# Attention and routed experts on one core: all units of the first batch ahead of the second's, six of them early, the second LayerNorm in halves

## The chip, the core and the metric

The kernel runs on one core of a Trainium2 chip. Five engines each work through a list of their own in order: TensorE (PE; its weight loads are shown apart as PEld), VectorE (DVE), ScalarE (ACT), GpSimd (POOL) and SyncE (SP), which only starts transfers. They meet at semaphores: an instruction waits at its place in the list, and all behind it on that engine waits too. The metric is the device time of one execution in microseconds (us).

## What is computed

Two batches of 512 tokens with 128 features go through cross-attention to 32 context keys (16 heads of 8) and then through a mixture of 32 experts, of which each token uses 6, with one shared expert.

```python
x = x + xattn(layernorm(x), ctx)                 # 16 heads, 32 keys per batch
xf = layernorm(x)
scores = sigmoid(xf @ gate_weight.T)             # 32 experts in 8 groups of 4
# the 4 best groups, in them the 6 best experts; their scores / sum * 2.5
routed = sum_e combine[:, e] * (silu(xf @ gu[e, :64].T) * (xf @ gu[e, 64:].T)) @ dn[e].T
x = x + routed + (silu(xf @ sg.T) * (xf @ su.T)) @ sd.T
```

## The kernel before

Features or expert rows lie on the 128 partitions and the 512 tokens of a batch on the columns of one PSUM bank. Two experts of 64 rows make a pair; pair 0 is the shared expert and pairs 1 to 16 are routed, so each batch has 17 **units** and there are 34 in all, numbered in the order in which they are worked. To keep float32 accuracy, each factor of a matrix product is split into a rounded high part and the remainder as low part, and one product is three matmuls (high by high, low by high, high by low), which accumulate (`wide`, L873, L874, L877). The last matmul is held until the low part is there.

One unit takes these steps:

- PE: three matmuls **gate**(n) and three **up**(n), each into its own bank.
- ACT: **silu**(n) of the gate bank into `act_g` (L492).
- DVE: **gated**(n), `act_g` times the up bank, into `gu`, which lies in the space of the raw weights (L751). For units that are worked ahead of the router, ACT copies the up bank out first (L498) and POOL multiplies (L401).
- DVE: **weighted**(n), `gu` times the routing weight of each token, into `h` (L772). The weights stand in a PSUM bank, put there by one matmul (**spread**, L1007), or in SBUF (`routes`), put there by a transfer that copies one row over 64 partitions.
- ACT: **high**(n), `h` rounded into `h_hi`, which in the trace is `q_hi` (L509). POOL: **low**(n), the remainder, `q_lo` in the trace (L393).
- PE: three matmuls **down**(n), added to the batch's result bank.

`act_g`, `h`, `h_hi`, `h_lo` and the gate and up banks exist twice, so that silu(n) waits for gated(n-2) and gate(n) for silu(n-2).

The order of every engine's list is written out by hand. Before the units stand the attention of both batches, interleaved, and on ACT and DVE or POOL the splitting of the 17 weight pairs (`w_hi` on ACT, L485; `w_lo` on DVE for six pairs, L737, and on POOL for eleven, L416). The second LayerNorm's reciprocal deviation is a power on POOL (L408). Then come units 0 to 5 of the first batch, whose router runs on DVE meanwhile (`route_groups`, `route_experts`, `route_weights`, `route_parts`), six units of the second batch with its router between them, and from unit 12 on the two batches in turn. From unit 16 on the lists of the three engines read, for each unit:

```python
silu(n); high_part(n - 1, ...)          # ACT
gated(n, ...); weighted_late(n, ...)    # DVE
gate(n); up(n); down(n - 2)             # PE
```

so that ACT's high part is always that of the unit before the one whose silu stands ahead of it. SP moves x and the weights in, then the routing rows of both batches out to DRAM at once and 18 transfers of 256 KB back.

Of the kernel before, what the change touches and what calls it, by code (L numbers as in the profile page):

```python
# [22 lines left out]
F32 = mybir.dt.float32  # L23
# [7 lines left out]
B = 2  # L31
# [13 lines left out]
W_PAIR = W_GU + W_D  # L45
K = 6
SPREAD_BY_DMA = PAIRS + 1 - (K + 2)
LATE_CUT = 11
GU_ROW0_OVER = K * 512 // W_PAIR - K
WARM = 9  # L50
UNITS = B * (PAIRS + 1)
AHEAD = B * K


SPREAD_BEHIND = [(AHEAD - 3, AHEAD - 2), (AHEAD - 1, AHEAD), (AHEAD + 1, AHEAD + 2), (AHEAD + 3,)]
PARTS = 3
W_CUTS = [0, 3, K, 11, PAIRS + 1]
# [5 lines left out]
SMALL = [("ctx4T", B * P), ("wk", P), ("wv", P), ("wq", P), ("wo", P), ("bq", 1), ("bk", 1),  # L63
         ("bv", P), ("bo", P), ("gate", EXPERTS), ("ebias", EXPERTS)]
# [10 lines left out]
SMALL_AT, SMALL_W = columns(SMALL)  # L75


def xattn_moe(nc, x_tok, small_in, weights_in, route_rows, out_t):
    ctx = ExitStack()
    with ctx:  # L80
# [9 lines left out]
        routes = sb("routes", [P, SPREAD_BY_DMA * T])  # L90
# [83 lines left out]
        act_g = [sb(f"act_g{b}", [P, SEQ]) for b in range(B)]  # L174
        gu = [raw_w[:, n * SEQ:(n + 1) * SEQ] for n in range(AHEAD)]
        h = [sb(f"h{b}", [P, SEQ]) for b in range(B)]
        h_hi = [q_hi[:, b * SEQ:(b + 1) * SEQ] for b in range(B)]
        h_lo = [q_lo[:, b * SEQ:(b + 1) * SEQ] for b in range(B)]
# [9 lines left out]
        x_in = [sem(f"x_in{b}") for b in range(B)]  # L188
        small_in_s = sem("small_in")
        w_in = [sem(f"w_in{n}") for n in range(len(W_CUTS) - 1)]  # L190
        rows_out = sem("rows_out")
        routes_in = [sem(f"routes_in{s}") for s in range(2)]
# [9 lines left out]
        xb_ready = sem("xb_ready")  # L202
        pool_step = sem("pool_step")
        kblk_lo_ready = sem("kblk_lo_ready")
        vext_ready = sem("vext_ready")
        h_lo_ready = sem("h_lo_ready")
        rstd_ready = sem("rstd_ready")
        gu_row0_ready = sem("gu_row0_ready")

        std_ready = sem("std_ready")  # L210
        smax_t_ready = sem("smax_t_ready")
        w_hi_ready = sem("w_hi_ready")
        k_hi_ready = sem("k_hi_ready")
        table = sem("table")
        xn_hi_ready = sem("xn_hi_ready")
        q_hi_ready = sem("q_hi_ready")
        probs_ready = sem("probs_ready")
        att_t_ready = sem("att_t_ready")
        yn_hi_ready = sem("yn_hi_ready")
        sigmoid_ready = sem("sigmoid_ready")  # L220
        comb_t_ready = sem("comb_t_ready")
        comb_rows_ready = sem("comb_rows_ready")
        silu_ready = sem("silu_ready")
        up_read = sem("up_read")
        h_hi_ready = sem("h_hi_ready")

        vec_step = sem("vec_step")
        kv_read = sem("kv_read")
        small_hi_ready = sem("small_hi_ready")
        var_ready = sem("var_ready")  # L230
        xn_ready = sem("xn_ready")
        xn_lo_ready = sem("xn_lo_ready")
        q_lo_ready = sem("q_lo_ready")
        smax_ready = sem("smax_ready")
        kblk_hi_ready = sem("kblk_hi_ready")
        w_lo_ready = sem("w_lo_ready")
        att_ready = sem("att_ready")
        y_ready = sem("y_ready")
        yn_ready = sem("yn_ready")
        yn_lo_ready = sem("yn_lo_ready")  # L240
# [3 lines left out]
        late_lo_ready = sem("late_lo_ready")  # L244
        result_ready = [sem(f"result_ready{b}") for b in range(B)]

        kv_done = sem("kv_done")
        xn_t_done = sem("xn_t_done")
        q_done = sem("q_done")
        score_done = sem("score_done")  # L250
        smax_t_done = sem("smax_t_done")
        score_t_done = sem("score_t_done")
        av_done = sem("av_done")
        att_t_done = sem("att_t_done")
        proj_done = sem("proj_done")
        yn_t_done = sem("yn_t_done")
        logits_done = sem("logits_done")
        score_back = sem("score_back")
        comb_t_done = sem("comb_t_done")
        comb_rows_done = sem("comb_rows_done")  # L260
# [5 lines left out]
        def gated_up_to(n):  # L266

            return (gu_row0_ready, n + 1) if isinstance(n, int) and n < K else (gu_ready, n - K + 1)

        def routed_up_to(n):  # L270

            return None if n in (0, K) else n if n < K else n - 1
# [7 lines left out]

        def keys_of(keys, b):

            return keys[:, b * KEYS:(b + 1) * KEYS].bitcast(F32).unsqueeze(1).broadcast_to([P, HEADS, KEYS])

        def router_scores(b):

            return bank[6 + b][:, SEQ // 2:SEQ // 2 + TPB * EXPERTS].rearrange("p (t e) -> p t e", t=TPB)
# [6 lines left out]
        @block.sync  # L294
        def _(sp):
            for b in range(B):
                sp.dma_start(row(x, b), x_tok[:, b * SEQ:(b + 1) * SEQ]).then_inc(x_in[b], 16)
# [5 lines left out]
            sp.wait_ge(comb_rows_ready, B)  # L303
            sp.dma_start(route_rows[:, :], comb_rows[:]).then_inc(rows_out, 16)
            sp.wait_ge(rows_out, 16)
            for n in range(SPREAD_BY_DMA):
                if n >= 2:
                    sp.wait_ge(routes_in[n % 2], 2 * 16 * (n // 2))
                for j in range(2):
                    expert = (K + 1 + n) * 2 + j  # L310
                    sp.dma_start(routes[j * INTER:(j + 1) * INTER, n * T:(n + 1) * T],
                                 route_rows[expert:expert + 1, :].broadcast_to([INTER, T])
                                 ).then_inc(routes_in[n % 2], 16)
            for b in range(B):
                sp.wait_ge(result_ready[b], 1)
                sp.dma_start(out_t[:, b * SEQ:(b + 1) * SEQ], row(result, b)).then_inc(out_done, 16)
            sp.wait_ge(out_done, 16 * B)

        @block.gpsimd
        def _(pool):  # L320
            steps = [0]

            def step(ins):
# [26 lines left out]
                                    channel_multiplier=1).then_inc(neg_pick_set, 1)  # L350

            pool.wait_ge(heads_set, 1)
            pool.wait_ge(k_hi_ready, 1)
            for b in range(B):
                nc.gpsimd.tensor_tensor(kblk_hi[:, b], keys_of(k_hi, b), head_mask(),
                                        ALU.mult).then_inc(kblk_hi_ready, 1)
            pool.wait_ge(kv_read, 1)
            for b in range(B):
                nc.gpsimd.tensor_tensor(kblk_lo[:, b], keys_of(k_lo, b), head_mask(),
                                        ALU.mult).then_inc(kblk_lo_ready, 1)  # L360

            pool.wait_ge(kv_read, 2)
            for b in range(B):
# [3 lines left out]
                                        ALU.mult).then_inc(vext_ready, 1)  # L367
                nc.gpsimd.tensor_copy(v_ext[:, b, :, HPG * HD:VE_W],
                                      local_head[:, :, 0].unsqueeze(1).broadcast_to([P, HG, HPG])
                                      ).then_inc(vext_ready, 1)  # L370

            pool.wait_ge(small_in_s, 16)
            for b in range(B):
# [833 lines left out]
```

## Time and profile before

| | us |
|---|---|
| median of three runs (140.52 to 150.67) | 141.3 |
| profiled execution, its own time | 141.3 |
| its span, first to last instruction | 139.6 |
| PE busy | 122.1 (88%) |
| DVE busy | 99.4 (71%) |
| POOL busy | 81.6 (58%) |
| ACT busy | 72.6 (52%) |
| mean granted PE clock, share of full speed | 0.974 |

The profiled execution has the median's time, and 1.7 us of it lie outside the span. A timeline row gives the start from the span's begin, the length, the engine, the line, what is written from what, and in brackets the idle time before it with what ended it. A matmul row's length holds its way through the array, and matmuls follow one another faster than that: the step from start to start is what one costs.

### The profile page before, as it was taken

To read this page: it belongs to the slowest core of one execution; us is meant where nothing else is said; L and a number is where in the kernel's file an instruction comes from. 1 tells how busy PE (TensorE), PEld (TensorE's weight loads), DVE (VectorE), ACT (ScalarE), POOL (GpSimd) and SP (SyncE) were. 2 spreads that over 40 slices of the span, in tenths; PEclk is the share of its full clock that TensorE was granted. 3 is DMA by queue.
4 is the path that set the end of the run, shared out by engine and by line. 5 is a ranking of instruction groups with operands and counts; after the bars stand their busy time and mean duration, and the time that the engine had idled before them with its cause. 6 is when DMAs were issued, how large, how long until landed. Compare 5 with 4: busy or idle time off the path is not lost. (4 is left out here: it accounts for less than half of the span.)

```text
span 139.6 us, 1755 instructions
## 1 busy us (share of the span) xinstructions
PE 122.1 (88%) x541; PEld 84.3 (60%) x541; DVE 99.4 (71%) x225; ACT 72.6 (52%) x129; POOL 81.6 (58%) x88
## 2 busy tenths in 40 slices
PE   5739899999999692899778999999989898989991
PEld 2225355966977571565445767776868686868840
DVE  0499975626599989348998266647979898989790
ACT  4005665657968631878333855545455555555601
POOL 6365994058696677318533378856666666666620
PEclk9986999999999999689999999999999999999999
DMA  4998000000000000000000148988850000000003
GB/s 104 386 435 344 0 0 0 0 7 0 0 0 0 2 2 0 5 0 0 0 0 0 40 134 189 249 195 245 201 144 0 0 0 5 0 0 2 0 0 150
DMA packets 2793, 9.91 MB, mean 71 GB/s; under 512 B 448, under 2 KB 448, under 8 KB 2656
## 3 DMA queue, kind: packets, MB, share of 16 engines
q1 hardware_dynamic: 2640, 9.24, 21.6%
q10 hardware_dynamic: 144, 0.56, 1.2%
q8 instruction: 4, 0.07, 0.2%
q14 instruction: 5, 0.04, 0.1%
HBM read 9.14 MB, written 0.66 MB: 70 GB/s over the span
## 5 line engine op out<-in xcount | busy, mean ns | idle before, releaser
L393 POOL TENSOR_TENSOR q_lo<-h,q_hi 128x512 fp32r<-128x512 f32 x30 | 42.0, 1411 | 26.1 <-ACT q_hi L509 26.0
L492 ACT ACTIVATE act_g<-bank 128x512 f32<-128x512 f32 x34 | 20.1, 596 | 25.4 <-PE bank L877 24.5
L873 PE MATMUL bank<-yn_hi,w_hi 128*128 128x512 f32 x68 | 28.9, 426 | 1.8 <-DVE raw_w L751 1.7
L877 PE MATMUL bank<-yn_lo,w_hi 128*128 128x512 f32 x68 | 27.3, 401 | 0.0
L874 PE MATMUL bank<-yn_hi,w_lo 128*128 128x512 f32 x68 | 27.2, 400 | 0.0
L751 DVE TENSOR_TENSOR raw_w<-bank,act_g 128x512 f32<-128x512 f32 x28 | 19.2, 687 | 9.7 <-PE bank L877 9.3
L772 DVE TENSOR_TENSOR h<-routes,raw_w 128x512 f32<-128x512 f32 x18 | 22.8, 1267 | 2.1 <-POOL q_lo L393 0.7
L509 ACT ACTIVATE q_hi<-h 128x512 fp32r<-128x512 f32 x30 | 18.9, 630 | 10.2 <-DVE h L772 9.9
L873 PEld LDWEIGHTS bank<-yn_hi,w_hi 128*128 128x128 f32 x68 | 13.0, 191 | 5.7 <-DVE raw_w L751 2.9
L416 POOL TENSOR_TENSOR w_lo<-raw_w,w_hi 128x384 fp32r<-128x384 f32 (+1 forms) x11 | 11.1, 1038 | 8.2 <-ACT w_hi L485 6.9
L877 PE MATMUL bank<-q_lo,w_hi 128*128 128x512 f32 x32 | 13.3, 416 | 2.0 <-POOL q_lo L393 2.0
L877 PEld LDWEIGHTS bank<-yn_lo,w_hi 128*128 128x128 f32 x68 | 12.9, 190 | 3.1
L772 DVE TENSOR_TENSOR h<-bank,raw_w 128x512 f32<-128x512 f32 x14 | 9.6, 686 | 7.1 <-PE bank L1007 6.7
L874 PEld LDWEIGHTS bank<-yn_hi,w_lo 128*128 128x128 f32 x68 | 13.0, 190 | 2.6
L873 PE MATMUL bank<-q_hi,w_hi 128*128 128x512 f32 x32 | 14.3, 447 | 0.0
L874 PE MATMUL bank<-q_hi,w_lo 128*128 128x512 f32 x32 | 12.5, 390 | 0.0
L401 POOL TENSOR_TENSOR raw_w<-raw_w,act_g 128x512 f32<-128x512 f32 x6 | 7.7, 1288 | 5.0 <-ACT raw_w L498 4.3
L877 PEld LDWEIGHTS bank<-q_lo,w_hi 128*128 128x128 f32 x32 | 6.0, 188 | 5.5 <-POOL q_lo L393 4.5
L477 ACT ACT_TABLE_LOAD x6 | 7.7, 1283 | 1.3 <-PEq L1199 1.2
L485 ACT ACTIVATE w_hi<-raw_w 128x384 fp32r<-128x384 f32 (+1 forms) x17 | 8.0, 507 | 0.0
L939 PEld LDWEIGHTS bank<-v_ext,routes 128*128 128x128 f32 x64 | 7.7, 192 | 0.1
L939 PE MATMUL bank<-v_ext,routes 128*128 128x36 f32 x64 | 7.6, 272 | 0.0
(137 smaller groups left out, 185.0 us busy)
## 6 DMA issues: line engine op xcount, KB each, us to landing
routes<-route_rows_dram SPq DMA_DIRECT2D x18, 256.0 KB, 4.1
raw_w<-weights_dram SPq DMA_DIRECT2D x2, 576.0 KB, 6.5
raw_w<-weights_dram SPq DMA_DIRECT2D x1, 1152.0 KB, 11.0
raw_w<-weights_dram SPq DMA_DIRECT2D x1, 960.0 KB, 8.8
small<-small_dram ACTq DMA_DIRECT2D x1, 545.0 KB, 4.8
routes<-x_tok_dram SPq DMA_DIRECT2D x2, 256.0 KB, 4.8
out_t_dram<-att_t SPq DMA_DIRECT2D x2, 256.0 KB, 2.0
route_rows_dram<-comb_rows SPq DMA_DIRECT2D x1, 128.0 KB, 2.0
```

The lines of the kernel that those rows point to most:

```text
L393: nc.gpsimd.tensor_tensor(h_lo[j][:], (src or h[j])[:], h_hi[j][:].bitcast(F32), ALU.subtract).then_inc(h_lo_ready, 1)
L401: nc.gpsimd.tensor_tensor(gu[n][:], gu[n][:], act_g[n % 2][:], ALU.mult).then_inc(gu_row0_ready, 1)
L416: nc.gpsimd.tensor_tensor(w_lo[pair][:], raw_w[:, pair * W_PAIR:pair * W_PAIR + n], w_hi[pair][:].bitcast(F32), ALU.subtract).then_inc(lat ...
L485: nc.scalar.activation(w_hi[pair][:], raw_w[:, at:at + split_width(pair)], ACT.Copy).then_inc(w_hi_ready, 1)
L492: nc.scalar.activation(act_g[j][:], bank[2 + b][:], ACT.Silu).then_inc(silu_ready, 1)
L509: nc.scalar.activation(h_hi[j][:], src[:], ACT.Copy).then_inc(h_hi_ready, 1)
L751: nc.vector.tensor_tensor(gu[at][:], bank[4 + b][:], act_g[j][:], ALU.mult).then_inc(gu_ready, 1)
L772: nc.vector.tensor_tensor(h[j][:], route, gu[at][:], ALU.mult).then_inc(h_ready, 1)
L873: nc.tensor.matmul(out, lhs_t[0], rhs[0], start=start, stop=False)
L874: nc.tensor.matmul(out, lhs_t[1], rhs[0], start=False, stop=False)
L877: return nc.tensor.matmul(out, lhs_t[0], rhs[1], start=False, stop=stop)
L939: last = nc.tensor.matmul((bank[2 + b] if t < 2 else bank[b])[:, at:at + VE_W], probs[:, b, g, t * P:(t + 1) * P], v_ext[:, b, g], start=T ...
```

## The change

The units are renumbered: 0 to 16 are the first batch's, 17 to 33 the second's (33 is its shared pair). The first batch's attention stands in front on all engines, and the second's fills in between. In detail:

- `small` comes in two parts, both on SP, between the two parts of x. Two of the four tiles of the first LayerNorm go to ACT, and all tiles of the second LayerNorm do, with `nmr` (minus mean times reciprocal deviation) as an added step on DVE; the first batch's second LayerNorm is done in two halves of 256 tokens.
- All 17 `w_lo` are made on POOL. Eight stand ahead of the first batch's power, six behind it, then gated(1), low(0) and the rest. `w_hi` 8 to 16 on ACT stand behind the first batch's LayerNorm.
- down(0) stands right behind gate(2) on PE, ahead of the second batch's projection. On DVE the second batch's residual stands ahead of `route_experts` of the first.
- Only units 1 to 5 are spread by a matmul; 27 transfers of 256 KB bring the other routing weights, eleven behind the first batch's rows and sixteen behind the second's.
- The residual is put into the result banks by four transposes instead of four float32 matmuls.
- From unit 7 on, each step's ACT and DVE list follow `DOWN_AFTER` (which downs stand behind up(n) on PE). Three downs are single float32 matmuls without a split (units 16, 32, 33; before two were), and the last unit's product, matmul, copy and store are cut in halves.

```diff
-W_CUTS = [0, 3, K, 11, PAIRS + 1]
+W_CUTS = [0, 3, 6, 11, PAIRS + 1]
+RAW_DOWN = (PAIRS, UNITS - B, UNITS - 1)
+DOWN_AFTER = {n: (n - 2,) for n in range(15, UNITS)}
+DOWN_AFTER.update({7: (1,), 8: (2, 3), 9: (4,), 10: (5, 6), 11: (7,), 12: (8, 9), 13: (10,), 14: (11, 12)})
...
+            for n in range(K + 1, UNITS):
+                first, *second = [m for m in DOWN_AFTER.get(n + 1, ()) if m not in RAW_DOWN] or [None]
+                if first is not None:
+                    high_part(first)
+                if n == K + 2:
+                    load_table(ACT.Sigmoid)
+                    sigmoid(1)
+                    load_table(ACT.Silu)
+                silu(n)
+                for m in second:
+                    high_part(m)
...
+            for n in range(K + 1, UNITS):
+                for m in DOWN_AFTER.get(n + 1, (UNITS - B,)):
+                    weighted(m)
+                if n < UNITS - 1:
+                    gated(n)
+                if n == 9:
+                    route_groups(1)
+                if n == 10:
+                    route_experts(1)
+                if n == 11:
+                    route_weights(1)
```

The first place is ACT's list between the first batch's router logits (`score_t`) and the first high part (`q_hi`). Before:

```order
L467 ACTIVATE score_t<-bank6 32x512
L477 ACT_TABLE_LOAD
L477 ACTIVATE act_scratch<-eps_col 128x1
L485 ACTIVATE w_hi16<-raw_w 128x256
L492 ACTIVATE act_g0<-bank2 128x512
L451 ACTIVATE att_t<-bank3 128x512
L498 ACTIVATE raw_w<-bank4 128x512
L492 ACTIVATE act_g1<-bank2 128x512
L498 ACTIVATE raw_w<-bank5 128x512
```

Now:

```order
L573 ACTIVATE score_t<-bank7 32x512
L531 ACT_TABLE_LOAD
L531 ACTIVATE act_scratch<-eps_col 128x1
L582 ACTIVATE w_hi10<-raw_w 128x384
L589 ACTIVATE act_g0<-bank2 128x512
L582 ACTIVATE w_hi11<-raw_w 128x384
L589 ACTIVATE act_g1<-bank4 128x512
L606 ACTIVATE q_hi<-raw_w 128x512
L595 ACTIVATE raw_w<-bank3 128x512
L582 ACTIVATE w_hi12<-raw_w 128x384
L582 ACTIVATE w_hi13<-raw_w 128x384
```

Only one weight pair was left to round at this place; now seven are, and they stand between the first units' work.

The second place is POOL's list around its first low part (`q_lo`). Before:

```order
L416 TENSOR_TENSOR w_lo16<-raw_w,w_hi16 128x256
L401 TENSOR_TENSOR raw_w<-raw_w,act_g0 128x512
L401 TENSOR_TENSOR raw_w<-raw_w,act_g1 128x512
L407 TENSOR_SCALAR var_eps<-mv2 128x4
L408 TENSOR_TENSOR rstd2<-var_eps,minus_half 128x4
L401 TENSOR_TENSOR raw_w<-raw_w,act_g0 128x512
L393 TENSOR_TENSOR q_lo<-raw_w,q_hi 128x512
```

Now:

```order
L456 TENSOR_TENSOR w_lo12<-raw_w,w_hi12 128x384
L456 TENSOR_TENSOR w_lo13<-raw_w,w_hi13 128x384
L471 TENSOR_TENSOR raw_w<-raw_w,act_g1 128x512
L477 TENSOR_TENSOR q_lo<-raw_w,q_hi 128x512
L456 TENSOR_TENSOR w_lo14<-raw_w,w_hi14 128x384
L471 TENSOR_TENSOR raw_w<-raw_w,act_g0 128x512
L456 TENSOR_TENSOR w_lo15<-raw_w,w_hi15 128x384
```

The weights were all split ahead of the units; now the unit work stands behind and between them.

The third place is the end of ACT's list, where the buffer numbers tell the units apart: `act_g1` and `h1` belong to odd units, `act_g0` and `h0` to even ones. Before:

```order
L492 ACTIVATE act_g1<-bank3 128x512
L509 ACTIVATE q_hi<-h0 128x512
L492 ACTIVATE act_g0<-bank2 128x512
L509 ACTIVATE q_hi<-h1 128x512
L492 ACTIVATE act_g1<-bank3 128x512
L596 ACTIVATE att_t<-bank1 128x512
```

Now:

```order
L589 ACTIVATE act_g1<-bank4 128x512
L606 ACTIVATE q_hi<-h1 128x512
L589 ACTIVATE act_g0<-bank2 128x512
L589 ACTIVATE act_g1<-bank4 128x512
L690 ACTIVATE att_t<-bank1 128x256 x2
```

Before, behind silu(31) stood high(30) and behind silu(32) high(31); now high(31) stands behind silu(31) and ahead of silu(32). It is so in every step from unit 7 on.

## Rows read from the trace of the kernel before

**Rows 1.** Busy time by stretch: start:end, length, then busy us (x instructions) of each engine.

```profile
core 0: us, PE busy (x) PEld busy (x) DVE busy (x) ACT busy (x) POOL busy (x), PEclk, DMA share, GB/s
0.00:41.29 41.29, 35.97 (x177) 23.00 (x177) 25.97 (x70) 22.43 (x43) 25.76 (x46) 0.96 0.28 108
41.29:64.66 23.37, 18.98 (x88) 12.97 (x86) 17.65 (x73) 14.76 (x27) 13.12 (x13) 0.93 0.01 1
64.66:92.94 28.28, 25.85 (x114) 17.91 (x114) 19.19 (x44) 14.20 (x25) 17.17 (x14) 1.00 0.37 92
92.94:134.61 41.67, 39.71 (x165) 30.12 (x163) 35.34 (x38) 20.66 (x35) 25.57 (x18) 1.00 0.21 55
134.61:139.60 4.99, 1.61 (x4) 0.30 (x2) 1.29 (x2) 0.60 (x1) 0.00 (x0) 0.95 0.28 105
```

**Rows 2.** Timeline to the first expert: start, us, engine, line, out<-in, idle before.

```profile
12.17 2.05 POOL L359 TENSOR_TENSOR kblk_lo<-k_lo,head_of_row 128x512 fp32r<-128x512 f32 x2 [2.58 <-DVE k_lo L793]
...
22.63 0.10 POOL L419 MEMSET minus_half<- 128x4 f32 x1
...
35.33 1.05 POOL L408 TENSOR_TENSOR rstd<-var_eps,minus_half 128x4 f32<-128x4 f32 x1
...
38.39 0.60 ACT L451 ACTIVATE yn_hi<-bank 128x512 fp32r<-128x512 f32 x1
```

**Rows 3.** Timeline: what ACT's and POOL's preparing work takes.

```profile
27.48 0.92 ACT L485 ACTIVATE w_hi<-raw_w 128x384 fp32r<-128x384 f32 x2
...
62.14 1.28 ACT L477 ACT_TABLE_LOAD   x1
...
63.54 1.07 ACT L492 ACTIVATE act_g<-bank 128x512 f32<-128x512 f32 x2
...
31.57 3.10 POOL L416 TENSOR_TENSOR w_lo<-raw_w,w_hi 128x384 fp32r<-128x384 f32 x3 [1.45 <-ACT w_hi L485]
...
44.93 2.58 POOL L401 TENSOR_TENSOR raw_w<-raw_w,act_g 128x512 f32<-128x512 f32 x2 [1.14 <-ACT raw_w L498]
```

**Rows 4.** Timeline of DVE in the first batch's router.

```profile
44.75 0.18 DVE L701 TENSOR_SCALAR g_sel<-g_mark 128x32 f32<-128x32 f32 x1
...
47.70 0.68 DVE L675 TENSOR_TENSOR routes<-bank,routes 128x512 f32<-128x512 f32 x1
...
50.65 0.29 DVE L722 TENSOR_TENSOR comb<-chosen,ch_rec 128x128 f32<-128x128 f32 x1
```

**Rows 5.** Timeline of the links between DVE, ACT and POOL in an expert unit.

```profile
84.05 0.68 DVE L772 TENSOR_TENSOR h<-bank,raw_w 128x512 f32<-128x512 f32 x1
...
84.77 0.63 ACT L509 ACTIVATE q_hi<-h 128x512 fp32r<-128x512 f32 x1 [1.39 <-DVE h L772]
85.30 0.58 ACT L492 ACTIVATE act_g<-bank 128x512 f32<-128x512 f32 x1
...
106.24 0.69 DVE L751 TENSOR_TENSOR raw_w<-bank,act_g 128x512 f32<-128x512 f32 x1 [0.23 <-PE bank L877]
107.02 1.60 DVE L772 TENSOR_TENSOR h<-routes,raw_w 128x512 f32<-128x512 f32 x1
...
109.32 0.69 DVE L772 TENSOR_TENSOR h<-routes,raw_w 128x512 f32<-128x512 f32 x1
...
106.76 1.32 POOL L393 TENSOR_TENSOR q_lo<-h,q_hi 128x512 fp32r<-128x512 f32 x1 [1.29 <-ACT q_hi L509]
```

**Rows 6.** Timeline of PE in the late units, around one down matmul.

```profile
110.17 0.39 PE L873 MATMUL bank<-q_hi,w_hi 128*128 128x512 f32 x1
110.40 0.39 PE L874 MATMUL bank<-q_hi,w_lo 128*128 128x512 f32 x1
111.23 0.50 PE L877 MATMUL bank<-q_lo,w_hi 128*128 128x512 f32 x1 [0.44 <-POOL q_lo L393]
```

**Rows 7.** Busy time of one stretch; the last figures are granted clock, DMA share, GB/s.

```profile
57.00:60.40 3.40, 3.40 (x11) 1.87 (x9) 0.27 (x1) 2.42 (x5) 1.28 (x1) 0.52 0.02 5
```

**Rows 8.** Timeline of ACT at the end.

```profile
136.52 0.60 ACT L596 ACTIVATE att_t<-bank 128x512 f32<-128x512 f32 x1 [3.92 <-PE bank L1164]
```

More of the change, by code:

```diff
@@ L173, in xattn_moe @@
         w_lo = [sb(f"w_lo{p}", [P, split_width(p)], F32R) for p in range(PAIRS + 1)]
[L174 to L178, printed above, removed]
-        result = att_t
+        nmr = sb("nmr", [P, B * TPB])
+        nmr2 = sb("nmr2", [P, B * TPB])
@@ L565, in _ @@
+            silu(4)
+            up_out(4)
+            high_weights(16)
+            rows(0)
+            normalise_again(1, range(TPB), 1)
+            silu(5)
+            evacuate(comb_t[:, 0:SEQ], router_bank[0][:].bitcast(BF16)[0:PARTS * EXPERTS, 0:SEQ],
                      comb_t_done, 1, comb_t_ready)
-            up_out(4)
-            load_table(ACT.Sigmoid)
-            sigmoid(1)
             up_out(5)
-            split_high(1)
-            load_table(ACT.Silu)
-            silu(5, 0, 1)
@@ L868, in _, with high @@
+            dve.wait_ge(h_ready, UNITS - 1 - RING)
+            for half in range(2):
+                cols = slice(half * 2 * P, (half + 1) * 2 * P)
+                nc.vector.tensor_tensor(gu(UNITS - 1)[:, cols], up_bank[(UNITS - 1) % 2][:, cols],
+                                        act_g[(UNITS - 1) % 2][:, cols], ALU.mult).then_inc(last_gu_ready, 1)
         @block.tensor
         def _(pe):
-            def wide(out, lhs_t, rhs, low=None, start=True, stop=True):
+            def high(out, lhs_t, rhs, start=True):
@@ L945, in project @@
[L945 to L955 removed]
+                    pe.wait_ge(q_hi_ready[b], 1)
@@ new lines, in up @@
+            def up(n):
+                b, pair = unit(n)
+                if n == 0:
+                    pe.wait_ge(probs_ready[1], 4)
+                elif n == 1:
+                    pe.wait_ge(yn_lo_ready[0], 2)
+                elif ahead(n - 2):
+                    pe.wait_ge(up_read, n - 2)
+                else:
+                    pe.wait_ge(*gated_at(n - 2))
+                operands = weights_of(pair, slice(P, 2 * P)), (row(yn_hi, b), row(yn_lo, b))
+                high(up_bank[n % 2][:], *operands)
+                low(up_bank[n % 2][:], *operands).then_inc(up_done, 1)
@@ new lines, in _ @@
+            gate(2)
+            down(0)
+            project(1, 0, 4, 1)
+            up(2)
+            gate_up(3)
+            gate_up(4)
+            turn_rows(0)
+            gate_up(5)
+            turn_parts()
+            gate(6)
+            turn_yn(1, 0, 4)
+            up(6)
+            spread(1)
+            logits(1)
+            inject(1)
+            gate(7)
+            spread(2)
+            up(7)
+            spread(3)
+            down(1)
+            gate(8)
+            spread(4)
```

1203 lines of the change are left out of this document (638 added, 565 removed).

## Prediction

> **What bounds the kernel now.** I began with the busy time by stretch, cut where the expert work changes its order [rows 1]. The first expert's gate product starts at 41.29 us, unit 7's at 64.66, the first one that has a unit of each batch on either side (unit 16) at 92.94, and the last product at 134.61. PE is busy for 36.0 of 41.3, 19.0 of 23.4, 25.9 of 28.3 and 39.7 of 41.7 us. So PE is near its limit in the last two stretches, and the first two hold waits.
>
> In the front, timelines tell what the first gate waits for: not PE, though its share is high, but POOL's power, which ends at 36.38, and the normalising behind it (`yn_hi` ends at 38.99) [rows 2]. POOL gets there through its own setup list, which idles 2.58 us at `kblk_lo` and ends at 22.73, and through five `w_lo`. In the late units one product costs 0.23 us, the step from 110.17 to 110.40 [rows 6], and a unit has nine: 2.1 us. From 92.94 on there are 18 units in 41.67 us, 2.32 each, so waits make up only about 0.2 of a unit [rows 1]; one of them is the third down product's, 0.44 us for POOL's low part [rows 6].
>
> The chain from unit to unit is read from the links in one unit [rows 5]: weighted 0.69 us on DVE when nothing else runs, high 0.54 to the next start on ACT, silu 0.58, gated 0.69 on DVE. In the present order these rest on work two units back: silu(n) stands ahead of high(n-1), so a turn of that loop of some 2.6 us serves two units and PE stays the bound.
>
> **The change, part by part. Front.** On POOL `kblk_lo`'s 2.58 us of idle should go, since `k_lo` on DVE now stands ahead of the second batch's statistics, and the setup list then ends at about 20.2. Eight `w_lo` of 1.03 us (three took 3.10 [rows 3]) now stand ahead of the power where five stood: 28.4. Two powers of halves at 1.05 each, if their size doesn't matter: 30.5. From the power's end to `yn_hi`'s end are 2.6 us now; for the second half alone I take 2.3 and then 0.7 to the gate, since the logits no longer stand ahead of it with their own wait: **33.5 instead of 41.3**, a gain of 7.8. Its bounds are 32 and 35: powers of a half could cost 0.5, and ACT, which now also normalises, could be behind by the four exponentials of the second batch (0.6 each, as one ACT pass over 512 columns [rows 2]).
>
> **First gate to unit 7's gate.** Here I expect the gain to be given back. From `yn_hi`'s end at 32.8 ACT's list reads (order above): switch to Sigmoid 1.40 us (a load's start to the next work, 62.14 to 63.54 [rows 3]), two `w_hi` 0.92, sigmoid 0.6, switch to Silu 1.40, `w_hi` 0.46, silu(0) 0.54, `w_hi` 0.46, silu(1) 0.54, high(0) 0.6, up_out(1) 0.55, `w_hi`12 and 13 0.92: 8.4, to 41.2. Only then can POOL finish `w_lo`13 (42.8), gated(1), 1.29 of [rows 3] (44.1), and low(0), 1.3 (45.4). PE has done the first two products of down(0) at about 40.2, and its third waits **5.2 us**. Behind it on PE are queued the second batch's projection, up(2) and all later; behind that projection on DVE its residual, and behind that, by the new order, `route_experts(0)`.
>
> So: projection done at 47.0 (1.2 us of it for the lower clock that I expect after such a wait: the granted clock was 0.52 in 57.00 to 60.40 [rows 7], in a stage in which PE idled 4.4 us [rows 1]). DVE needs 6.2 us from there for residual, experts and weights (44.75 to 50.94 [rows 4], with the residual between): the first batch's weights at 53.2. POOL meanwhile does `w_lo`14 (whose `w_hi` comes at about 49.3), gated(2), `w_lo`15, gated(3), a short `w_lo`16, gated(4): 55.9, and the second batch's power: 57.0. Normalising, transposes and `yn_hi` behind silu(5) and the other ACT work: 60.7; logits, residual transposes: **gate(7) at 62.5**. That is 29.0 us for what takes 23.4 now. Bounds: 26 (the w_hi overlap more than I think) and 32.
>
> **The loop.** From unit 7 on each step reads high(n-1), silu(n) on ACT and weighted(n-1), gated(n) on DVE. Then weighted(n) cannot start before gated(n), which waits for silu(n), which stands behind high(n-1), which waits for weighted(n-1). One turn now serves one unit: weighted 0.69 + 0.04 to ACT, high 0.54, silu 0.58 + 0.04 to DVE, gated 0.69 + 0.09 for semaphores and start: **2.69 us**, against PE's 2.1. While units 7 to 14 catch up two downs in some steps, the lists still make the same circle, because both engines work in order. The weighted product took 1.60 us while POOL read SBUF beside it and 0.69 alone [rows 5]; in the loop POOL's low(n-1), 1.3 long, starts when high(n-1) ends and is over when weighted(n) starts (0.6 + 0.7 later), so I take 0.69 there. Bounds: 2.50 without the handing over, 2.9 if 0.2 of that contention stays.
>
> Units 7 to 14: 8 turns, 21.5; the second batch's router is 6.0 more on DVE within the circle (3.0 groups and experts as [rows 4] twice over); ACT's Sigmoid, with a switch before and behind it, is 3.4: 30.9, and gate(15) is at 93.5. PE would need 21.4 alone. Bounds 28 and 33, as router steps may fall into DVE's own idle.
>
> Units 15 to 33: gated(15) follows its gate by 2.4 (three gate, three up products, silu), then 17 turns of 2.69, less 1.15 because unit 16 has no high part: gated(32) at 93.5 + 2.4 + 45.7 - 1.1 = 140.5. Nine spreads fewer on PE (9 x 0.23 = 2.1) and transposes for residual products lie under the loop's waits and gain nothing. The 27 transfers of 256 KB where 18 were: DMA share is 0.37 and 0.21 in these stretches [rows 1], so with half as much again it stays well below full; nothing.
>
> **Tail.** weighted, high, low and down of unit 32, unit 33's product in halves, two half copies and stores. From the end of the last copy (137.12) to the span's end are 2.5 us now [rows 8], which stay; with 4.3 ahead of them the tail from gated(32) on is 6.8. Span 147.3. The profiled execution has 1.7 us outside its span and the median's own time: **149.0 us, 5% slower**.
>
> **Two rules beside the rows.** The row shows 1.40 us from a table load's start to the next instruction, with nothing between [rows 3]. The Trainium skill, "ScalarE: Activation LUTs", section "What ACT_TABLE_LOAD costs", gives 1283 ns for the load and about 1380 ns more for a drain, 2.66 us for a switch. By it the four switches on the path would add 4 x 1.26 = 5 us to the sum, 154. The load's length agrees (1.28); no drain shows in these rows, and the measurement decides, so the sum goes without it.
>
> **Rivals.**
> *The clock drops in the loop.* PE idles 0.6 of each 2.69 us. The granted clock was 1.00 in the stretch 64.66 to 92.94 with 2.4 us idle in all [rows 1], and 0.52 in the stage with long waits [rows 7], the lower of its two levels, 1.2 instead of 2.4 GHz. Were it lower for half of the late units, nine products would take 2.1/0.52 = 4.0 there, 1.3 more than the loop: 19 x 0.5 x 1.3 = 12, about **161**. For it: more idle than in any late stretch now. Against: each idle is short. (The Trainium skill, "TensorE: Matmul & The Clock Gate", section "A second HAM failure mode: psum-queue depth-cycling", tells of small idle gaps between groups of products that make the clock go to and fro; the late rows here, with gaps of 0.4, keep 1.00.) Chance 0.07.
> *The middle stall stays away.* If `w_hi`8 to 13 are done earlier (ACT waits for transposes less than I think), low(0) is early, the wait of 5.2 us falls away and what follows it: 149.0 - 5.3 = **143.7**. Against: these seven stand behind the LayerNorm in ACT's list. Chance 0.17.
> *The loop doesn't bind; the other side.* If links overlap (high starting while weighted drains, gated while silu drains), so that a turn comes under some 2.25 us, PE's nine products and their rest set the pace. At 2.1 a unit the 19 late units give 19 x 0.59 = 11.2 less: **137.8**, faster than before. For it: PE has fewer products in all and starts 7.8 us earlier. Against: each link's row is read with its start after the other's end [rows 5]; at 2.25 or more the gain does not reach 2%. Chance 0.10.
>
> **How the numbers follow.** The forecast case has 0.66, with its own range of 144 to 155 (stage bounds of 3 us each, 0.2 a turn over 25 turns, not all on one side). About 2% is what a measurement of this kernel can tell: 138.5 to 144.1 us. Faster is the third rival, 0.10; within 2% the second, 0.17; slower is forecast and clock, 0.73. The range from 140 to 156 takes in the forecast and the second rival and leaves out 0.17.
>
> **What would show it.** A first gate at 32 to 35 us; the third down(0) product with 4 to 6 us of idle ahead of it, ended by POOL's `q_lo`; gate(7) at 60 to 65; from gate(15) on, steps between gates of 2.6 to 2.8 us, ACT's silu mostly released by DVE through `q_hi` rather than by PE, and PE idle by 0.5 us a unit at a granted clock near 1.00. Steps of 2.1 to 2.3 us between gates would make the prediction wrong; so would a clock well under 1.

## The result, and the profile after

The changed kernel takes 223.2 us (221.8 to 224.3, four runs) beside 141.1 for the kernel before: 1.584 times as long, 95% interval 1.577 to 1.591. The forecast was 149, with a range of 140 to 156. The sign was right and the size was wrong by 74 us, so something stands in the time that is in no term of the sum and in no rival. Some executions of any kernel fall into a slower state of the chip: a time below with a range is the median of all executions, and ratios and differences between kernels are taken from the executions outside that state (157.1 us for the split kernel below).

The profiled execution of after has a span of 221.6 us. Its busy time, cut at the first gate product, unit 7's, unit 15's and unit 33's (the same columns as [rows 1]; the last figures are the granted clock, the DMA share and GB/s):

```profile
0.00:45.24 45.24, 41.18 (x161) 28.18 (x162) 19.02 (x60) 22.57 (x47) 24.84 (x46) 0.80 0.26 98
45.24:74.39 29.15, 20.84 (x95) 15.40 (x93) 14.25 (x57) 16.18 (x34) 17.26 (x17) 0.83 0.03 8
74.39:111.35 36.96, 27.18 (x99) 16.85 (x97) 16.87 (x53) 14.63 (x25) 16.27 (x13) 0.93 0.13 51
111.35:206.97 95.62, 63.94 (x162) 38.01 (x161) 24.82 (x36) 19.94 (x36) 21.80 (x17) 0.77 0.14 53
```

Against the forecast of 33.5, 29.0, 31.0 and some 47 us, the second stretch came out as worked out (29.15), the first is 11.7 us longer, the third 6 and the fourth nearly 49. In the fourth, 18 units take 5.3 us each, and no engine is busy for more than 67% of it. The page's chain of waits and its row of DMA issues (transfer, queue, count, KB each) tell what runs in it:

```profile
DMA 40%; SPq 28%; PE 20%; DVE 4%; ACT 3%; POOL 2%; issue 1%; DVEq 0%
...
DMA  6950000000000111111111101111111111111201
...
routes<-route_rows_dram SPq DMA_DIRECT2D x27, 256.0 KB
```

The first line gives shares of the span on the chain that ended last: 68% of it is DMA and the queue that feeds it. The second is the DMA share in tenths, 40 slices: from the fourteenth slice nearly to the end it is 1. In the stretches above it is 0.13 to 0.14 and 51 to 53 GB/s, and 0.13 is 2 of 16 engines. The same two views of the kernel before, whose 18 transfers are as large:

```profile
DMA  4998000000000000000000148988850000000003
...
routes<-route_rows_dram SPq DMA_DIRECT2D x18, 256.0 KB, 4.1
```

There the slices read 8 and 9 while the routing weights come, and a transfer lands 4.1 us after its issue with others beside it. In the changed kernel they come one by one, and the DVE timeline of the late units has their pace:

```profile
151.57 0.69 DVE L870 TENSOR_TENSOR h<-routes,raw_w 128x512 f32<-128x512 f32 x1 [2.55 <-DMA routes<-route_rows_dram]
153.45 0.69 DVE L850 TENSOR_TENSOR raw_w<-bank,act_g 128x512 f32<-128x512 f32 x1 [1.18 <-ACT act_g L589]
156.69 0.69 DVE L870 TENSOR_TENSOR h<-routes,raw_w 128x512 f32<-128x512 f32 x1 [2.56 <-DMA routes<-route_rows_dram]
```

Weighted waits for its transfer in each unit, from one to the next 5.12 us: 256 KB in 5.12 us are 51 GB/s. The 27 transfers take 27 x 5.12 = 138 us one behind the other. The first is issued at 69.30 and the second batch's sixteen from 128.58 on, and so the last cannot land much before 210, whatever the engines do; weighted(32) waits for it until 213.94.

What changed in a transfer is its shape, not its size. Before, one transfer copied one row over 64 partitions; now one copies a pair's two rows, each over 64:

```python
# before: outermost dimension 64
route_rows[expert:expert + 1, :].broadcast_to([INTER, T])
# after: outermost dimension 2
route_rows[2 * (pair - 1):2 * pair, b * SEQ:(b + 1) * SEQ].unsqueeze(1).broadcast_to([2, INTER, SEQ])
```

The Trainium skill, "DMA: Bandwidth & Descriptors", section "Why a DMA increments its semaphore by 16 and not by 1", states that a transfer is split over the largest number of engines, up to 16, that divides the slowest dimension (sizes of 1 not counted) of both its access patterns. The traces agree: share 0.13 here, with a slowest dimension of 2, and slices of 8 and 9 tenths in the kernel before, where it is 64.

### The profile page after: what moved, and what is told of

It is laid out like the page before. It is cut to its first block, busy times and chain, and to the rows that moved or that the text cites. A ratio compares the mean times of both kernels' runs of the same rounds, so it can differ in the third digit from the quotient of the medians.

```text
span 221.6 us, 1760 instructions
## 1 busy us (share of the span) xinstructions
PE 160.4 (72%) x526; PEld 102.3 (46%) x526; DVE 77.7 (35%) x211; ACT 75.6 (34%) x145; POOL 81.5 (37%) x92
## 4 chain that ended last, share of the span: by engine, by line
DMA 40%; SPq 28%; PE 20%; DVE 4%; ACT 3%; POOL 2%; issue 1%; DVEq 0%
DMA routes<-route_rows_dram 31%; SPq L373 27%; DMA route_rows_dram<-comb_rows 7%; PE bank L1036 4%; PE bank L951 2%; DMA small<-small_dram 2%; PE bank L947 2%; PE bank L948 2%; PE bank L1021 2%; PE bank L956 1%; PE bank L1052 1%; PE bank L979 1%; PE bank L1162 1%; PE bank L1176 1%; PE bank L1308 1%
## 5 line engine op out<-in xcount | busy, mean ns | idle before, releaser
L477 POOL TENSOR_TENSOR q_lo<-h,q_hi 128x512 fp32r<-128x512 f32 x30 | 38.4, 1284 | 97.8 <-ACT q_hi L606 97.8
L870 DVE TENSOR_TENSOR h<-routes,raw_w 128x512 f32<-128x512 f32 x27 | 18.6, 690 | 63.1 <-DMA routes<-route_rows_dram 63.1
L947 PE MATMUL bank<-q_hi,w_hi 128*128 128x512 f32 x31 | 16.7, 539 | 29.4 <-ACT q_hi L606 29.4
L947 PE MATMUL bank<-yn_hi,w_hi 128*128 128x512 f32 x68 | 34.9, 513 | 1.6 <-ACT act_g L589 1.6
L948 PE MATMUL bank<-yn_hi,w_lo 128*128 128x512 f32 x68 | 33.3, 489 | 0.0
L951 PE MATMUL bank<-yn_lo,w_hi 128*128 128x512 f32 x68 | 32.8, 483 | 0.0
L951 PE MATMUL bank<-q_lo,w_hi 128*128 128x512 f32 x31 | 18.2, 588 | 15.4 <-POOL q_lo L477 14.8
L947 PEld LDWEIGHTS bank<-q_hi,w_hi 128*128 128x128 f32 x31 | 6.6, 213 | 40.6 <-ACT q_hi L606 40.3
L456 POOL TENSOR_TENSOR w_lo<-raw_w,w_hi 128x384 fp32r<-128x384 f32 (+1 forms) x17 | 16.6, 997 | 20.1 <-ACT w_hi L582 20.1
L951 PEld LDWEIGHTS bank<-q_lo,w_hi 128*128 128x128 f32 x31 | 6.9, 222 | 29.1 <-POOL q_lo L477 28.9
L951 PEld LDWEIGHTS bank<-yn_lo,w_hi 128*128 128x128 f32 x68 | 16.7, 245 | 4.4
L1036 PEld LDWEIGHTS bank<-v_ext,routes 128*128 128x128 f32 x64 | 11.8, 268 | 1.4 <-issue 1.0
L1036 PE MATMUL bank<-v_ext,routes 128*128 128x36 f32 x64 | 11.6, 340 | 0.0
L1176 PE MATMUL bank<-warm 128*128 128x512 bf16 x18 | 7.5, 558 | 1.4 <-POOL warm L403 1.4
```

The source lines that it names most:

```text
L456: nc.gpsimd.tensor_tensor(w_lo[pair][:], raw_w[:, pair * W_PAIR:pair * W_PAIR + n], w_hi[pair][:].bitcast(F32), ALU.subtract).then_inc(w_l ...
L477: nc.gpsimd.tensor_tensor(h_lo[i % 2], product_of(n), h_hi[i % 2].bitcast(F32), ALU.subtract).then_inc(h_lo_ready, 1)
L870: nc.vector.tensor_tensor(h[n % 2][:], route, gu(n), ALU.mult).then_inc(h_ready, 1)
L947: nc.tensor.matmul(out, lhs_t[0], rhs[0], start=start, stop=False)
L948: nc.tensor.matmul(out, lhs_t[1], rhs[0], start=False, stop=False)
L951: return nc.tensor.matmul(out, lhs_t[0], rhs[1], start=False, stop=stop)
```

## The experiments

Two kinds of runs follow: those that tell the transfers from the rest, and those that test the steps of the prediction on a kernel whose transfers are mended. "The split kernel" is the changed one with that mending alone.

### The transfers: one row each, in either kernel

```diff
-                sp.dma_start(slot(s), route_rows[2 * (pair - 1):2 * pair, b * SEQ:(b + 1) * SEQ]
-                             .unsqueeze(1).broadcast_to([2, INTER, SEQ])).then_inc(ready, 16)
+                for j in range(2):
+                    expert = 2 * (pair - 1) + j
+                    sp.dma_start(routes[j * INTER:(j + 1) * INTER, s * SEQ:(s + 1) * SEQ],
+                                 route_rows[expert:expert + 1, b * SEQ:(b + 1) * SEQ].broadcast_to([INTER, SEQ])
+                                 ).then_inc(ready, 16)
... (DVE's waits for a pair count to 32 instead of 16)
```

> The changed kernel with one edit: each of the 27 transfers of a pair's routing weights (outermost dimension: its 2 rows) becomes two transfers of one row each, spread over 64 partitions. Bytes and order stay. Theory 'two engines': the pair's form keeps a transfer on 2 of the 16 DMA engines (256 KB in 5.1 us at 51 GB/s, DMA share 0.13 = 2/16), so the split one lands in 2 to 4 us at a DMA share of 0.5 or more, DVE no longer waits for it, steps between gates fall from 5.1 us to 2.1 to 2.8, and the time falls to 144 to 163 us (gate(7) at 74.4 as measured, plus 84.8 by the prediction's loop = a span of 159; 69 if PE's 2.1 us a unit binds). Rival 'bytes or rows': what is slow is reading one DRAM row of 2 KB 64 times; then the pace stays at 5 us a unit and the time at 210 to 224.

Measured: 158.4 us (157.1 to 161.0), 1.120 of before (1.110 to 1.131). DVE waits for no routing weights any more. The other direction, in the kernel before:

```diff
-                for j in range(2):
-                    expert = (K + 1 + n) * 2 + j
-                    sp.dma_start(routes[j * INTER:(j + 1) * INTER, n * T:(n + 1) * T],
-                                 route_rows[expert:expert + 1, :].broadcast_to([INTER, T])
...
+                expert = (K + 1 + n) * 2
+                sp.dma_start(routes[:, n * T:(n + 1) * T],
+                             route_rows[expert:expert + 2, :].unsqueeze(1).broadcast_to([2, INTER, T])
... (the waits count one transfer a pair instead of two)
```

> The kernel before with one edit: its 18 transfers (one row of 4 KB to 64 partitions each) become 9 transfers of two rows each (outermost dimension 2). Theory 'two engines': 512 KB at 51 GB/s are 10.2 us a pair of units; nine from 80.7 on end at 173, and the time rises from 141 to about 180 us. Rival 'bytes or rows': nothing changes, 141.

Measured: 182.7 us in one run, where 180 was expected. Its row of issues and the wait behind it (total us, times, longest), then the split kernel's row:

```profile
routes<-route_rows_dram SPq DMA_DIRECT2D x9, 512.0 KB
...
DVE h L771 <- DMA routes<-route_rows_dram: 54.7, 8, 8.0
```

```profile
routes<-route_rows_dram SPq DMA_DIRECT2D x54, 128.0 KB, 2.9
```

The bytes are the same in each pair of kernels; the slow form costs 66 us in one and 42 in the other, so it is the form. The rival (reading one row 64 times is what is slow) falls, since the split kernel reads its rows as often.

### The loop of high, silu, gated and weighted

In the split kernel ACT's order is put back from unit 14 on:

```diff
-                if first is not None:
+                if first is not None and n < 14:
                     high_part(first)
...
                 silu(n)
+                if first is not None and n >= 14:
+                    high_part(first)
```

> As the split kernel, and on ACT from unit 14 on silu(n) stands ahead of high(n-1) again. Theory 'loop' (weighted, high, silu, gated one behind the other, 2.69 us a unit): steps between gates fall to 2.1 to 2.3 us and the time is 8 to 11 us under the split kernel's. Rival 'PE sets the pace': steps are 2.1 to 2.3 us in the split kernel already, and the time is the same within 2 us.

Measured: 151.5 us (149.8 to 154.8), about 6 less than the split kernel, where 8 to 11 were expected. And the kernel before with the changed order, in its loop from unit 16 on:

```diff
-                silu(n, 0, 0)
                 high_part(n - 1, 1, weighted=n - 2)
-                silu(n + 1, 1, 1)
+                silu(n, 0, 0)
                 if n + 1 < UNITS - 1:
                     high_part(n, 0, weighted=n - 1)
+                silu(n + 1, 1, 1)
```

> The kernel before with one edit: in ACT's list from unit 16 on high(n-1) stands ahead of silu(n), as in the changed kernel. Theory 'loop': the steps between gates there grow from 2.32 to the 2.60 us that the split kernel shows, 18 units give 5 us, time 145 to 147. Rival 'PE sets the pace': 140.8, nothing changes.

Measured: 146.2 us (145.5 to 147.1), 1.039 of before (1.034 to 1.044). So the order costs 5 to 6 us in either kernel. The late units, first with the changed order (the split kernel with warm products, below: from unit 15's gate to unit 33's, which take 45.53 us in the split kernel too), then with the order put back (the same units), then before with the changed order (from unit 16's gate to unit 32's) and before as it is (the same units):

```profile
98.49:144.02 45.53, 41.93 (x162) 28.97 (x161) 24.80 (x37) 19.98 (x36) 22.05 (x17) 1.00 0.30 99
```

```profile
100.89:142.43 41.54, 39.38 (x162) 29.75 (x161) 35.72 (x39) 21.70 (x37) 24.89 (x18) 1.00 0.33 108
```

```profile
92.26:133.65 41.39, 37.16 (x145) 25.85 (x144) 21.92 (x32) 16.78 (x30) 20.11 (x16) 1.00 0.21 56
```

```profile
92.94:129.69 36.75, 34.79 (x145) 26.64 (x144) 31.21 (x33) 18.43 (x32) 22.48 (x16) 1.00 0.23 62
```

45.53 and 41.54 us for 18 units are 2.53 and 2.31 each; 41.39 and 36.75 for 16 are 2.59 and 2.30. One turn of the circle in the first of these, DVE and then ACT:

```profile
129.77 0.69 DVE L853 TENSOR_TENSOR raw_w<-bank,act_g 128x512 f32<-128x512 f32 x1 [1.18 <-ACT act_g L592]
130.50 0.69 DVE L873 TENSOR_TENSOR h<-routes,raw_w 128x512 f32<-128x512 f32 x1
132.37 0.69 DVE L853 TENSOR_TENSOR raw_w<-bank,act_g 128x512 f32<-128x512 f32 x1 [1.19 <-ACT act_g L592]
```

```profile
131.22 0.63 ACT L609 ACTIVATE q_hi<-h 128x512 fp32r<-128x512 f32 x1 [1.48 <-DVE h L873]
131.76 0.58 ACT L592 ACTIVATE act_g<-bank 128x512 f32<-128x512 f32 x1
```

Gated at 129.77, weighted at 130.50, high at 131.22, silu at 131.76, the next gated at 132.37: 0.73 + 0.72 + 0.54 + 0.61 = 2.60 us, each waiting for the one before it. The granted clock is 1.00 throughout, though PE idles 3.6 us in the stretch, a little in each unit.

With silu ahead, DVE becomes busier for the same work (35.72 instead of 24.80 us). The timeline has the reason:

```profile
124.21 1.61 DVE L875 TENSOR_TENSOR h<-routes,raw_w 128x512 f32<-128x512 f32 x1
125.74 0.68 DVE L855 TENSOR_TENSOR raw_w<-bank,act_g 128x512 f32<-128x512 f32 x1
126.45 0.69 DVE L875 TENSOR_TENSOR h<-routes,raw_w 128x512 f32<-128x512 f32 x1
```

```profile
123.97 1.30 POOL L480 TENSOR_TENSOR q_lo<-h,q_hi 128x512 fp32r<-128x512 f32 x1 [1.29 <-ACT q_hi L609]
```

Two of three weighted products (both operands in SBUF) take 1.4 to 1.7 us, those that begin while POOL's low part runs, as in [rows 5]; the others take 0.69. The Trainium skill, "SBUF — State Buffer", section "Who interferes with whom", states that a DVE instruction with two inputs in SBUF contends with a GpSimd instruction that reads SBUF, and calls the port pair that they share an exclusive lock; the rows agree. The changed order avoids this meeting and is slower all the same: what it saves on DVE is less than what its circle costs.

### The clock in the front

Three bf16 products without use stand ahead of the second batch's query product:

```diff
             for t in range(TPB):
                 turn_max(0, t)
+            keep_warm(bank[1], 3)
             query_high(1)
```

> As the split kernel, and three more bf16 products without use (512 columns, 0.23 us each) on PE ahead of the second batch's query product at about 17 us. In the changed kernel the granted clock falls to 0.50 at 20.5 us, though PE has been busy nearly without a gap, and stays there until 34.7; PE is busy throughout, so at full clock that work takes 7 us less. Theory 'what PE did before 20.5 us was too little for the clock': it stays at 1.00 until 35 us, the first gate comes 4 to 7 us earlier and the time is 3 to 7 us under the split kernel's. Rival 'the fall comes whatever is put there': same clock, first gate 0 to 1 us later, time 0 to 1 us more.

Measured: 153.9 us (153.3 to 156.0), 3.4 less than the split kernel. The front in the changed kernel, then with the three products, then with four more at 33 us:

```profile
0.00:20.00 20.00, 16.68 (x62) 9.53 (x62) 10.39 (x36) 10.64 (x22) 15.51 (x36) 1.00 0.59 221
20.00:34.00 14.00, 14.00 (x54) 11.00 (x53) 4.91 (x9) 4.69 (x11) 7.71 (x8) 0.53 0.00 1
34.00:41.00 7.00, 6.56 (x34) 4.46 (x34) 2.88 (x14) 3.81 (x8) 1.42 (x2) 0.97 0.00 1
```

```profile
20.00:34.00 14.00, 13.24 (x76) 9.73 (x75) 7.14 (x23) 7.72 (x17) 9.16 (x10) 0.99 0.01 2
34.00:41.00 7.00, 7.00 (x28) 6.06 (x29) 0.85 (x2) 5.30 (x10) 1.92 (x2) 0.53 0.00 0
```

```profile
20.00:34.00 14.00, 13.68 (x78) 9.86 (x78) 6.95 (x22) 7.34 (x16) 8.91 (x10) 1.00 0.01 2
34.00:41.00 7.00, 6.58 (x46) 5.72 (x45) 2.32 (x6) 6.20 (x13) 1.97 (x2) 1.00 0.00 0
```

In the changed kernel PE does 54 products in 14 us, nearly all at the lower of its two levels (1.2 instead of 2.4 GHz), and is never idle; with three more ahead of that it does 76 in the same time at full clock. The clock then falls later, at 34 us, and with four products there it doesn't:

```diff
             head_sums(1, 1, 0)
+            pe.wait_ge(probs_ready[1], 2)
+            keep_warm(bank[2], 4)
             turn_yn(0, 0, 2)
```

> The split kernel with the three warm products at 17 us and four more at about 33 us (0.9 us, partly in a wait of 0.4 us), where the clock fell to 0.50 from 34 to 40.5 us in the run with three alone. Theory 'enough work just ahead keeps the clock': it stays near 1.00 to 41 us, 6.5 us of products at half speed become 3.3, and the time is 1.5 to 3 us under the 153.9 of that run. Rival 'the fall comes whatever is put there': the same clock, and the time 0 to 1 us more.

Measured: 153.4 us (151.9 to 156.6), 1.4 less than with the three products alone. The clock holds to 41 us and the first gate comes at 37.2 us instead of 39.3, but half of that is given back: the stretch behind it, first gate to gate(7), grew from 27.8 to 28.8 us, and in it PE's wait for POOL at down(0) from 3.9 to 4.6.

Each of these rows is from one execution, and the clock differs from one to the next. In the four profiles without the three products it fell at 20.8 us (the changed kernel), 19.4 (the split kernel), 25.8 (the order put back) and 19.9 (down(0) moved, below), in the third for only 3.4 us, though up to there its lists are those of the split kernel. In the seven with the three products it held to at least 33 us six times and fell from 26.9 to 30.3 us once (everything together, below). So it is shown that the fall comes earlier and more often without them, but not what decides on it.

### The wait at down(0), and what takes its place

```diff
             gate(2)
-            down(0)
             project(1, 0, 4, 1)
...
             gate_up(4)
+            down(0)
             turn_rows(0)
```

> As the split kernel, and on PE down(0) stands behind up(4) instead of ahead of the second batch's projection. Theory 'queue behind down(0)': the 3.9 us that PE waits there for POOL's first low part also delay projection, residual(1) on DVE, the router's rest, and up(2) with ACT's copy and w_hi behind it; with down(0) out of the way the stretch from the first gate to gate(7) falls from 29.1 to 24 to 26 us and the time from 158.4 to 153.5 to 155.5. Rival 'POOL's own chain': w_lo14 to 16, gated(2) to gated(4) and the power in between set gate(7); then the stretch falls by less than 1.5 us and the time stays at 157 to 158.5.

Measured: 155.8 us (152.5 to 158.4), 1.095 of before (1.078 to 1.111), 3.5 less than the split kernel; the intervals of the two just meet, so the time alone would not settle it. The profiles show what became of the wait. In the changed kernel PE's row at the stall, and PE's wait (total, times, longest) in the split kernel and with down(0) moved:

```profile
56.73 0.80 PE L951 MATMUL bank<-q_lo,w_hi 128*128 128x512 f32 x1 [3.85 <-POOL q_lo L477]
```

```profile
PE bank L954 <- POOL q_lo L480: 10.0, 23, 3.9
```

```profile
PE bank L954 <- POOL q_lo L480: 6.3, 21, 0.6
PE bank L1087 <- DVE comb L830: 3.6, 1, 3.6
```

The wait of 3.9 us is gone. In its place PE waits 3.6 us for the first batch's weights (`comb`), where it waited 2.5. The stretch from the first gate to gate(7) fell from 29.1 to 24.1 us, but not all of that is the edit's: in this profile the clock stayed at its lower level from 19.9 us to past the first gate, which came at 47.7 instead of 44.0, and the other engines' work did not all wait for it. Two profiles with the clock held through the front, without the edit (seven warm products) and with it (silu ahead from unit 9 on, below), give 2.9 us:

```profile
37.19:65.98 28.79, 19.55 (x94) 14.24 (x93) 14.25 (x57) 17.14 (x37) 17.45 (x17) 0.88 0.09 28
```

```profile
38.49:64.38 25.89, 19.40 (x94) 14.65 (x93) 14.58 (x57) 17.05 (x37) 17.34 (x17) 0.87 0.11 30
```

With everything together (silu ahead of high from unit 14 on, seven warm products, down(0) moved):

> The split kernel with all of it: silu ahead of high from unit 14 on (measured alone -6.9 us), three warm products at 17 us (alone -4.5), down(0) behind up(4) (expected -4), and four more warm products at about 33 us, where the clock still fell to 0.50 until 40 us. If the parts add: 158.4 - 6.9 - 4.5 - 4 - 2.5 = 140.5 us, the time of the kernel before. If they share waits (the clock falls later anyway, or PE binds sooner): 143 to 147.

Measured: 145.5 us (142.8 to 154.0), 1.034 of before (1.021 to 1.046), the second case. Whether the parts add up stays open all the same: the sum to 140.5 was made of differences that were taken too large and of two that had not been measured. With those measured (6, 3.4, 3.5 and 1.4, from 157.1) it comes to 142.8, and the two executions to compare with it took 142.8 and 144.7. Silu ahead from unit 9 on instead of 14:

> As the combination, with silu(n) ahead of high(m) from unit 9 on instead of 14. Theory 'loop': the same circle binds while units 7 to 14 catch up (31.4 us from gate(7) to gate(15) for 22.5 us of products), so this falls by 2 to 4 us. Rival 'the router and the two table switches bind there': same within 1 us.

Measured: 143.5 us (142.8 to 144.4), 1.023 of before (1.014 to 1.032); gate(7) to gate(15) fell from 31.4 to 29.9 us, so the circle did bind there, for 1.5 of the 2 to 4 us expected. The wait that took down(0)'s place was by then the largest that PE had, 4.8 us. The edit against it:

```diff
             route_groups(0)
-            residual(1, 0, 4, 1)
             route_experts(0)
             route_weights(0)
+            residual(1, 0, 4, 1)
             route_parts()
```

> As the combination with silu ahead from unit 9 on (143.5 us), and on DVE the second batch's residual and its statistics (2.4 us) stand behind the first batch's route_experts and route_weights again. There PE waits 4.8 us for the first batch's weights ahead of their transposes and its clock falls to 0.50 behind it. Theory 'router late because of the residual's place': the weights come about 4 us earlier (2 us of DVE idling and 2.4 us of residual), gate(7) 3 to 4 us earlier, time 139.5 to 141, level with the kernel before or 1% under it. Rival 'POOL's second power sets gate(7)': it ends at 57.0 in that run either way, and the time stays at 142.5 to 143.5.

Measured: 143.0 us (141.3 to 146.1), 1.012 of before (1.006 to 1.018). The weights come 4.8 us earlier and PE no longer waits for them; it waits 3.1 us a little later, for the parts into which DVE splits them, now behind the residual. gate(7) moved by only 1.3 us: mostly the rival. POOL's list at that place, whose last row is the second batch's power, and with the power put ahead of gated(3):

```profile
54.27 0.77 POOL L459 TENSOR_TENSOR w_lo<-raw_w,w_hi 128x256 fp32r<-128x256 f32 x1
55.01 1.26 POOL L474 TENSOR_TENSOR raw_w<-raw_w,act_g 128x512 f32<-128x512 f32 x1
56.23 1.05 POOL L466 TENSOR_TENSOR rstd<-var_eps,minus_half 128x4 f32<-128x4 f32 x1
```

```profile
52.93 1.01 POOL L466 TENSOR_TENSOR rstd<-var_eps,minus_half 128x4 f32<-128x4 f32 x1
53.91 1.28 POOL L474 TENSOR_TENSOR raw_w<-raw_w,act_g 128x512 f32<-128x512 f32 x1
```

> As the combination with the router's weights ahead of the second batch's residual (143.0 us), and on POOL the second batch's power stands behind w_lo15 instead of behind gated(4): it can start when DVE's variance is there (53.1) and end at 54.2 instead of 57.3. Theory 'POOL's second power sets gate(7) by now': ACT's normalising starts 3 us earlier, gate(7) comes 2.5 to 3 us earlier (63.1 to about 60.3), time 140 to 140.8, level with the kernel before. Rival 'gated(3) and gated(4), which then come later, hold up silu(5), silu(6) and gate(7)': gate(7) stays within 1 us, time 142 to 143.

Measured: 141.3 us (139.7 to 146.5), 1.003 of before (0.999 to 1.006): gate(7) came at 60.2 instead of 63.1, as expected. Of these 2.9 us, 2.3 are there at the start of the normalising on ACT; beside the rest the clock held at 1.00 from 56 to 64 us, where it was 0.61 without this edit. And with five warm products in the early wait:

> As that, and five more warm products stand on PE ahead of its wait for the second part of the small arrays (2.2 us at 5.2 to 7.4 us), behind which the clock was 0.60 to 0.63 from 8 to 12 us in the runs that waited long. Theory: the clock stays at 1.00, first gate 1 to 1.4 us earlier, time 139 to 140. Rival 'something else than PE (LayerNorm on ACT and DVE, POOL) sets the pace up to 13 us': first gate within 0.3 us, time the same.

Measured: 140.4 us (138.8 to 144.2), 0.993 of before (0.989 to 0.998), 0.9 less than without the five products. The profiles don't show where that comes from. The first gate came at 37.0 instead of 38.4, but 0.7 of the 1.4 us were left at gate(7) and nothing at gate(15), and both spans are 138.5. Nor can they test the reason given: the clock was 1.00 from 8 to 12 us in both, with the five products and without. This is the best version: level with the kernel before, at most 1% under it.

## Why the prediction was wrong, step by step

**The transfers** are the step that failed: "with half as much again it stays well below full; nothing". It multiplied a DMA share and never asked what shape the new transfers have; the text counted 27 transfers of 256 KB against 18 and priced bytes. The code names the outermost dimension of 2, and a price from it was to be had: at a share of 0.8 to 0.9 the kernel before moves some 200 GB/s, two engines of 16 would be an eighth of that, 25 GB/s and 10 us for 256 KB. That is dear by a factor of two, but far from nothing. The runs show 66 us for it (223.2 to 157.1). It is nearly all of the 74 us missed.

**The front** failed too: 33.5 us forecast, 45.2 measured, 37 to 48 in the kernels derived from it. The step "not PE, though its share is high, but POOL's power" was wrong, and already so for the kernel before, where PE has no gap from 20 us to the first gate. That row, and the best version's from its first product of queries and keys to its first gate:

```profile
20.00:41.29 21.29, 21.28 (x132) 15.85 (x130) 12.47 (x30) 14.85 (x30) 12.51 (x16) 1.00 0.00 1
```

```profile
11.42:37.01 25.59, 24.55 (x136) 17.84 (x139) 13.17 (x33) 16.82 (x35) 17.23 (x23) 1.00 0.11 46
```

POOL's setup list did shrink as worked out: in the split kernel with three warm products its eight `w_lo` end at 28.9 (forecast 28.4), and the two powers took 0.7 us each instead of 1.05. But the first power waits 1.6 us for DVE, which waits for PE's projection. PE's work ahead of the first gate was never added up. In the best version 1.4 of the 24.55 us are warm products, so without them and without any wait the gate would still be at 34.6 (an estimate: 11.42 + 24.55 - 1.40), and a saving on POOL alone could not bring it to 33.5. Most of the other 8 us of 45.2 go with the clock, which was at its lower level from 20.8 to 34.4 us and again from 41.4 to 48; in the front it was no term at all. The one rival on the clock was put in the late units, where it stayed at 1.00 with mended transfers.

**First gate to gate(7)** held: 29.0 forecast, 29.15 measured, and 5.2 forecast at down(0)'s third product against 3.85. That PE's queue behind it lengthens the stretch was right: moving down(0) gave 2.9 us there at like clocks. But that the number came out is in part luck. The first batch's weights then waited for DVE and gate(7) for POOL's second power anyway, as the later runs show, and 29.15 holds 3 us at the lower clock right behind the first gate, which the forecast did not have.

**The loop** held: 2.69 forecast (its terms add up to 2.67), 2.60 measured in a turn and 2.53 on average; 5 to 6 us in the two kernels with a single edit each. The step of the kernel before, taken as 2.32, is 2.30 from gate to gate. **Units 7 to 14**: 30.9 forecast, 31.4 measured with mended transfers; of its terms only the order was tested, and putting it back from unit 9 on gave 1.5 us, so that the turns, the router and the switches add up as the sum has them is not shown. The third rival (a turn under 2.25) is out.

So the forecast of 149 was close for a kernel whose transfers were not slow: the split kernel takes 157.1, and 153.7 with the clock held to 34 us. What is left is the front: in the latter profile the first gate is 5.8 us later than forecast, and the stretches behind it together are 1 us shorter.

The table switches: in the split kernel with warm products a load of 1.28 us at 37.09 and the next `w_hi` at 38.50, 1.41 us behind it, as in [rows 3] (0.2 us of it an activation of one column, which the prediction overlooked); the 2.66 us that the prediction gives from the Trainium skill, "ScalarE: Activation LUTs", section "What ACT_TABLE_LOAD costs", shows nowhere.

## What to carry to other kernels

Price a transfer by the shape of its access pattern before its bytes: the DMA share of a stretch, read as a number of engines (0.13 is 2 of 16), tells at once that a transfer is not spread. Before an engine off the path is called the bound, add up the work that the busiest one must do ahead of the point in question. And of a chain in which each engine works in order, count how many units one turn serves: silu ahead of high, with the same instructions, is worth 0.2 to 0.3 us a unit.

## What the runs showed of the hardware

- A transfer with an outermost dimension of 2 moved 51 GB/s at a DMA share of 0.13, 256 KB in 5.1 us; as two transfers of one row over 64 partitions, it landed in about 3 us with others beside it. In the kernel before the same form cost 42 us.
- A store of 64 KB (the second batch's rows) issued behind eleven such transfers in the same queue took 8.8 us until SP saw it landed; alone, the first batch's took 1.3.
- In the changed kernel the clock fell to its lower level at 20.8 us although PE was busy for 16.7 of the first 20 us and without a gap after that. With three products of 0.23 us ahead of that place it held to at least 33 us in six profiles of seven; without them it fell by 25.8 us in four of four, at places that differ by 6 us. In the late units with mended transfers, with short waits in each, it stayed at 1.00; with the waits for slow transfers it was 0.77 on average.
- The power of 128x2 elements took 0.70 to 0.72 us on POOL where 128x4 took 1.05: a half costs two thirds.
